# Two heads in one 32-row block of keys in the matrix-memory phase

**Trace summary.** How to read it: one execution, slowest core, us unless ns; L and a number is a source line. 1 busy time by engine, 2 the same in 40 slices (tenths; PEclk the granted TensorE clock), 3 DMA queues, 4 the chain that set the end, 5 groups by cost and what they waited for, 6 DMA issues and landing times. The chain is left out here.

```text
span 2195.7 us, 29224 instructions
## 1 busy us (share of the span) xinstructions
PE 1848.8 (84%) x8076; PEld 1236.8 (56%) x8076; DVE 1612.8 (73%) x3598; ACT 1250.5 (57%) x2280; POOL 1192.5 (54%) x1040
## 2 busy tenths in 40 slices
PE   7799999977899999677787888668888699968888
PEld 4677777755677777233342433336665365656666
DVE  5757677753666766489899899978888455656887
ACT  5457666642666766576565765426665433415665
POOL 1336556541455656377887878835555123433555
PEclk9779999969999999899999999889998699978999
DMA  6023333300332333111111121202221000002223
GB/s 162 1 77 108 110 97 107 115 12 10 103 109 101 105 109 99 39 59 68 58 68 58 58 68 68 67 30 83 84 85 40 1 1 0 1 1 70 81 82 116
DMA packets 82950, 148.82 MB, mean 68 GB/s; under 512 B 14983, under 2 KB 22404, under 8 KB 82820
## 3 DMA queue, kind: packets, MB, share of 16 engines
q1 hardware_dynamic: 82820, 147.32, 21.0%
HBM read 143.60 MB, written 3.67 MB: 67 GB/s over the span
## 5 line engine op out<-in xcount | busy, mean ns | idle before, releaser
L892 POOL TENSOR_TENSOR mlp_hl<-mlp_h,mlp_hh 128x512 fp32r<-128x512 f32 x416 | 536.2, 1291 | 431.6 <-ACT mlp_hh L838 415.8
L838 ACT ACTIVATE mlp_hh<-mlp_h 128x512 fp32r<-128x512 f32 x416 | 261.5, 629 | 237.6 <-PE bank L910 114.8
L908 PE MATMUL bank<-mlp_xh,f_hi 128*128 128x512 f32 x800 | 334.6, 418 | 40.8 <-DVE mlp_h L772 18.8
L1762 POOL TENSOR_TENSOR ssm_dbu<-ssm_du,ssm_bs 128x512 f32<-128x512 f32 x256 | 317.7, 1271 | 62.5 <-DVE ssm_st L1665 31.9
L760 DVE SCALAR_TENSOR_TENSOR bank<-bank,bu_sb,mlp_sil 128x512 f32<-128x512 f32 x256 | 193.6, 756 | 171.0 <-ACT mlp_sil L850 164.5
L910 PE MATMUL bank<-mlp_xh,f_lo 128*128 128x512 f32 x800 | 319.1, 399 | 0.0
L909 PE MATMUL bank<-mlp_xl,f_hi 128*128 128x512 f32 x800 | 318.4, 398 | 0.0
L772 DVE TENSOR_TENSOR mlp_h<-bank,mlp_wb 128x512 f32<-128x512 f32 x384 | 265.5, 691 | 24.3 <-DVE bank L760 7.1
L1964 PE MATMUL bank<-ssm_sc,ident 128*128 128x512 f32 x512 | 271.1, 656 | 1.0 <-DVE ssm_sc L1677 1.0
L1864 ACT ACTIVATE bank<-ssm_delta,ssm_negA 128x512 f32<-128x512 f32 x256 | 171.2, 688 | 137.7 <-DVE ssm_st L1665 136.5
L908 PEld LDWEIGHTS bank<-mlp_xh,f_hi 128*128 128x128 f32 x800 | 153.2, 192 | 93.4 <-DVE mlp_h L772 29.1
(11 more groups left out here) (427 smaller groups left out, 3409.5 us busy)
## 6 DMA issues: line engine op xcount, KB each, us to landing
mlp_wb<-mlp_rows SPq DMA_DIRECT2D x512, 128.0 KB, 2.9
ssm_bs<-ssm_rows SPq DMA_DIRECT2D x64, 512.0 KB, 3.5
mlp_wb<-mlp_rows SPq DMA_DIRECT2D x128, 256.0 KB, 3.1
X<-in_L_attn_a_x SPq DMA_DIRECT2D x4, 512.0 KB, 5.8
out<-X SPq DMA_DIRECT2D x8, 256.0 KB, 3.7
st<-in_L_ffn_w SPq DMA_DIRECT2D x3, 512.0 KB, 4.8
mlp_rows<-mlp_wT SPq DMA_DIRECT2D x16, 64.0 KB
ssm_cw<-in_L_attn_a_conv_w SPq DMA_DIRECT2D x1, 512.0 KB, 3.5
```

The costliest lines, as they stand in the source:

```text
L838: nc.scalar.activation(D["hh"][:, b, :], D["h"][:, b, :], ACT.Copy).then_inc(m_hh, 1)
L892: nc.gpsimd.tensor_tensor(D["hl"][:, b, :], D["h"][:, b, :], D["hh"][:, b, :].bitcast(FP32), ALU.subtract).then_inc(m_hl, 1)
L908: nc.tensor.matmul(dst, weights(k, q, 0), hi, start=start, stop=False)
L1762: G.tensor_tensor(D["dbu"][:, u % DBU_RING, :], D["du"][:, c % 2, blk, :], D["bs"][:, g % 2, n % GROUP, :], ALU.mult).then_inc(s_dbu, 1)
```

**Starting point.**

| what | value |
|---|---|
| median of 3 executions | 2203.8 us |
| profiled execution, its time | 2197.4 us |
| profiled execution, its span | 2195.7 us |
| PE busy in the span | 1848.8 us (84%) |
| DVE busy | 1612.8 us (73%) |
| ACT busy | 1250.5 us (57%) |
| POOL busy | 1192.5 us (54%) |
| mean granted PE clock | 0.927 |
| first and last product of scores (L2490) | 1745.9 and 1946.1 us |

**Reference program.**

```python
q = (x @ Wq).reshape(b, s, H, DHQK).transpose(0, 2, 1, 3)
k = (x @ Wk).reshape(b, s, H, DHQK).transpose(0, 2, 1, 3)
v = (x @ Wv).reshape(b, s, H, DHV).transpose(0, 2, 1, 3)
...
lfc = cumsum(log_sigmoid(f_pre))
log_D = lfc[..., :, None] - lfc[..., None, :] + i_pre[..., None, :]   # causal, else -inf
m = max(log_D, axis=-1)
Dmat = exp(log_D - m)
scores = einsum('bhsd,bhtd->bhst', q, k) / sqrt(8)
C = scores * Dmat
n = maximum(abs(sum(C, axis=-1)), exp(-m))
h = einsum('bhst,bhtd->bhsd', C / (n + 1e-6), v)
```

**Modification.** Head g*4+r now lives in block r, in rows g*8 to g*8+7 (g is 0 or 1), so all keys fit one tile. The two tiles of queries stay, each holding only its own group's heads and zeros elsewhere. A product of scores for block r takes both query tiles as its moving side, 256 columns. The state product is one matmul of 136 columns in place of two of 68. There are three `pre` blocks per chunk in place of four, the state is renewed by one DVE instruction in place of two, `kw` is made by two POOL instructions in place of one, and the decay is spread by 4 products in place of 8. The semaphore counts follow.

```diff
-            ("qT", [P, 2, 2, W], FP32), ("kT", [P, 2, 2, W], FP32), ("v1", [P, 2, MH, 32], FP32), ("oT", [P, 2, 2 * P], FP32),
-            ("k", [P, 2, MH * MQK], FP32), ("kw", [P, 2, MH, 32], FP32), ("D", [P, 2, MH * P], FP32),
+            ("qT", [P, 2, 2, W], FP32), ("kT", [P, 2, W], FP32), ("v1", [P, 2, MH, 32], FP32), ("oT", [P, 2, 2 * P], FP32),
+            ("k", [P, 2, MH * MQK], FP32), ("kw", [P, 2, P], FP32), ("D", [P, 2, MH * P], FP32),
...
                     pre(0, 0, k)
             weights(0, 0, 0)
             scores(0, 0, 0)
-            pre(1, 1, 1)
-
...
                     mid(c, par, b)
                     if any_ahead:
                         scores(*ahead)
-                    if b < NB - 1:
-                        if not is_last:
-                            pre(c + 1, 1 - par, (0, 2, 3)[b])
-                    elif far:
-                        pre(c + 2, par, 1)
+                    if b < PRES and not is_last:
...
-                    nc.vector.tensor_copy(D["qk_pad"][:, k, :, :].rearrange("p g (h d) -> p (g h) d", d=32)[:, :, 0:MQK],
-                                          ml_qk_w[:, k, :].rearrange("p (h d) -> p h d", d=MQK))
+                    of_block = D["qk_pad"][:, :, :].rearrange("p n (r x) -> p n r x", x=32)
+                    for g in range(2):
+                        nc.vector.tensor_copy(of_block[:, 1 if k else 2 * g, :, g * MQK:(g + 1) * MQK],
...
                 nc.vector.tensor_scalar(D["later"][:, :], D["later"][:, :], -1.0, None, ALU.mult)
                 nc.vector.tensor_copy(D["ind"][:, :].rearrange("p (h g) -> p g h", g=2), D["indf"][:, :].rearrange("p (g h) -> p g h", g=2))
-                nc.vector.tensor_copy(D["heads"][:, :, :].rearrange("p g (h d) -> p (g h) d", d=32),
-                                      D["head"][:, :, None].to_broadcast([P, MH, 32])).then_inc(g_const, 1)
+                of_block = D["heads"][:, :].rearrange("p (r x) -> p r x", x=32)
+                nc.vector.tensor_copy(of_block[:, :, 0:MQK], D["head"][:, 0:4, None].to_broadcast([P, 4, MQK]))
+                nc.vector.tensor_copy(of_block[:, :, MQK:32], D["head"][:, 4:8, None].to_broadcast([P, 4, 32 - MQK])).then_inc(g_const, 1)
...
                                          1e-6 if dst == "eT" else 0.0, None, ALU.add)
-            e.wait_ge(g_turn, 6 + 2 * NB)
+            e.wait_ge(g_turn, 6 + NB)
             V.tensor_copy(D["decay"][:, :].rearrange("p (c x) -> p x c", c=CHUNKS),
-                          banks[6][:, 0:2 * NB * CHUNKS].rearrange("p (x c) -> p x c", c=CHUNKS)).then_inc(g_const, 1)
...
-                for g in range(2):
-                    last = V.scalar_tensor_tensor(D["S"][:, b, g, :], D["S"][:, b, g, :],
-                                                  D["decay"][:, bass.ds(c * (2 * NB) + (g * NB + b), 1)],
-                                                  D["um"][:, k, g * 4 * MV1:(g + 1) * 4 * MV1], ALU.mult, ALU.add)
-                last.then_inc(g_state, 1)
+                V.scalar_tensor_tensor(D["S"][:, b, :, :], D["S"][:, b, :, :], D["decay"][:, bass.ds(c * NB + b, 1)],
+                                       D["um"][:, k, :].rearrange("p (g x) -> p g x", g=2), ALU.mult, ALU.add).then_inc(g_state, 1)
...
                 e.wait_ge(g_o, u + 1)
-                nc.gpsimd.tensor_tensor(D["kw"][:, k, :, 0:MQK], D["k"][:, k, :].rearrange("p (h d) -> p h d", d=MQK),
-                                        D["WT"][:, bass.ds(c * (NB * MH) + b * MH, MH), None].to_broadcast([P, MH, MQK]),
-                                        ALU.mult).then_inc(g_kw, 1)
+                for g in range(2):
+                    last = nc.gpsimd.tensor_tensor(
+                        D["kw"][:, k, :].rearrange("p (r x) -> p r x", x=32)[:, :, g * MQK:(g + 1) * MQK],
+                        D["k"][:, k, g * 4 * MQK:(g + 1) * 4 * MQK].rearrange("p (r d) -> p r d", d=MQK),
+                        D["WT"][:, bass.ds(c * (NB * MH) + (b * MH + g * 4), 4), None].to_broadcast([P, 4, MQK]), ALU.mult)
+                last.then_inc(g_kw, 1)
...
+                dst = D["qT"][:, par, k // 2, :] if k % 2 == 0 else D["kT"][:, par, :]
                 nc.scalar.activation(dst, TB[:, :], ACT.Copy, scale=1.0 if k % 2 == 0 else SCALE).then_inc(g_b0used, 1)
...
             def pre(c, par, k):
                 if not first(c):
-                    e.wait_ge(g_vkused, c * NB + ((2, 1, 3, 4)[k] - NB))
+                    e.wait_ge(g_vkused, c * NB + (k + 2 - NB))
                 if not (first(c) and k == 0):
                     e.wait_ge(g_b0used, pre_fill(c, k))
-                nc.tensor.matmul(TB[:, :].rearrange("p (b t) -> p b t", b=NB), D["qk_pad"][:, k % 2, k // 2, :],
...
 
-            for g in range(2):
-                for b in range(NB):
-                    at = (g * NB + b) * CHUNKS
-                    last = nc.tensor.matmul(banks[6][:, at:at + CHUNKS], D["heads"][32 * b:32 * (b + 1), g, :],
-                                            D["f"][32 * b:32 * (b + 1), :].rearrange("p (c t) -> p c t", t=P)[:, :, P - 1],
-                                            start=True, stop=True)
-
-                    last.then_inc(g_turn, 1)
-                    e.wait_ge(g_turn, 6 + g * NB + b + 1)
+            for b in range(NB):
+                at = b * CHUNKS
+                last = nc.tensor.matmul(banks[6][:, at:at + CHUNKS], D["heads"][32 * b:32 * (b + 1), :],
+                                        D["f"][32 * b:32 * (b + 1), :].rearrange("p (c t) -> p c t", t=P)[:, :, P - 1],
+                                        start=True, stop=True)
+
+                last.then_inc(g_turn, 1)
+                e.wait_ge(g_turn, 6 + b + 1)
             e.wait_ge(g_const, 4)
...
+                    e.wait_ge(g_b0used, pre_fill(c, PRES - 1) + 1)
                 for pair in ((2, 3), (0, 1)):
                     if pair[0] == 0:
                         e.wait_ge(g_oTused, u)
                         e.wait_ge(g_um, u)
-                    for g, r in ((g, r) for g in range(2) for r in pair):
+                    for r in pair:
                         at = slice(32 * r, 32 * (r + 1))
-                        last = nc.tensor.matmul(SB[r][:, g * P:(g + 1) * P], D["kT"][at, par, g, cols],
-                                                D["qT"][at, par, g, cols], start=True, stop=True)
+                        last = nc.tensor.matmul(SB[r][:, 0:2 * P].rearrange("p (g t) -> p g t", g=2), D["kT"][at, par, cols],
+                                                D["qT"][at, par, :, cols], start=True, stop=True)
                 last.then_inc(g_s, 1)
...
                 e.wait_ge(g_kw, u + 1)
-                for g in range(2):
-                    last = nc.tensor.matmul(SB[1][:, 2 * P + g * 4 * MV1:2 * P + (g + 1) * 4 * MV1],
-                                            D["kw"][:, k, g * 4:(g + 1) * 4, :].rearrange("p h d -> p (h d)"),
-                                            D["v1"][:, k, g * 4:(g + 1) * 4, 0:MV1], start=True, stop=True)
-                last.then_inc(g_oT, 1)
+                nc.tensor.matmul(SB[1][:, 2 * P:2 * P + n].rearrange("p (h d) -> p h d", h=MH), D["kw"][:, k, :],
+                                 D["v1"][:, k, :, 0:MV1], start=True, stop=True).then_inc(g_oT, 1)
```

More of the change, by code:

```diff
@@ L186, in build @@
             ("lnm", [P, 2, SUP, 2], FP32), ("lnv", [P, 2, SUP], FP32), ("lnr", [P, 2, SUP], FP32),
-            ("brows", [2, P], FP32), ("bcols", [P, 2], FP32), ("if_pad", [P, 2, 32], FP32), ("qk_pad", [P, 2, 2, P], FP32),
-            ("ones", [P, P], BF16), ("indf", [P, MH], FP32), ("ind", [P, MH], BF16), ("head", [P, MH], FP32), ("heads", [P, 2, P], FP32), ("blocks", [P, 4], FP32),
+            ("brows", [2, P], FP32), ("bcols", [P, 2], FP32), ("if_pad", [P, 2, 32], FP32), ("qk_pad", [P, 3, P], FP32),
+            ("ones", [P, P], BF16), ("indf", [P, MH], FP32), ("ind", [P, MH], BF16), ("head", [P, MH], FP32), ("heads", [P, P], FP32), ("blocks", [P, 4], FP32),
             ("causal", [P, P], BF16), ("later", [P, 2], FP32), ("restart", [P, NT], FP32),
@@ L194, in build @@
             ("WT", [P, CHUNKS * NB * MH], FP32), ("RT", [P, CHUNKS * NB * MH], FP32), ("eT", [P, CHUNKS * NB * MH], FP32),
-            ("decay", [P, CHUNKS * 2 * NB], FP32), ("S", [P, NB, 2, 4 * MV1], FP32),
+            ("decay", [P, CHUNKS * NB], FP32), ("S", [P, NB, 2, 4 * MV1], FP32),
             ("xc", [P, 2, W], FP32), ("ac", [P, 2, P], BF16), ("bm", [P, 2, MH, P], BF16),
-            ("qT", [P, 2, 2, W], FP32), ("kT", [P, 2, 2, W], FP32), ("v1", [P, 2, MH, 32], FP32), ("oT", [P, 2, 2 * P], FP32),
-            ("k", [P, 2, MH * MQK], FP32), ("kw", [P, 2, MH, 32], FP32), ("D", [P, 2, MH * P], FP32),
+            ("qT", [P, 2, 2, W], FP32), ("kT", [P, 2, W], FP32), ("v1", [P, 2, MH, 32], FP32), ("oT", [P, 2, 2 * P], FP32),
+            ("k", [P, 2, MH * MQK], FP32), ("kw", [P, 2, P], FP32), ("D", [P, 2, MH * P], FP32),
```

(53 more changed lines are left out.)

**Outcome.** The kernel now needs 0.5% less time.

The changed kernel takes 2187.5 us (median of 17 executions, 2181.97 to 2199.44) against 2198.43 us of the kernel before in the same comparison (17 executions, 2186.11 to 2215.46): a ratio of 0.995, 95% interval 0.9932 to 0.9968, some 7 to 15 us less.

What follows compares the result with a forecast made beforehand. The prediction took PE to bound the loop over the 32 units. Its terms, 2203.8 + 1.5 (scores) - 5.5 (state) - 8 (fourth block), gave 2191.8 us, stated as 2191, with 8 chances in 10 for 2178 to 2200 us.

Steps and rivals of the forecast that it cites:

- PE is the limit of the loop: Loop over 32 units: PE busy 24.62 of 26 us, DVE next at 15.88; only shortening PE's own work counts.
- half a microsecond: State product over 32 units: perhaps 0.5 us less than the 6 us gain, where PE waits for DVE anyway.
- Scores: half the products, the same columns, no gain, perhaps a loss of 1.5 us: Score products: records halve, 2048 columns stay; no gain, coarser overlap loses 0 to 3 us, say 1.5 us.
- the way to the other side: Scores: 256-column products stop overlapping other rows, 2.25 us for 1.27, 31 us more, 2222 us; slower by over 0.5%: 0.06.
- State: 0.2 us a unit, 5.5 us in all: State product: full loads set the pace; two loads take about 0.46 us for 0.66; 6 us less perhaps 0.5.
- The fourth block: 8 us: One block product per chunk goes, about 1.07 us of PE's time each; seven of eight lie in the loop: 8 us.
- double the price: Fourth block: one of the seven loop products lies in the slow-clock start, at perhaps double the price.
- The second POOL instruction for the weighted keys lies off PE's path: Second kw instruction: 0.29 us more on POOL, which sat idle 2.89 us before it; off PE's path.
- The single state update on DVE is off PE's path: State update on DVE: falls from 0.48 us to about 0.3 us, off PE's path.

**Why the prediction was right, and which of its terms were not.**

The kernel became faster by 0.5% (ratio 0.995, interval 0.9932 to 0.9968), 2187.5 us against 2198.43 us. The main cause is the fourth block: one of four block products per chunk of the matrix-memory loop is gone from the path, together with ScalarE's copy of it, which had held the bank that the turns of the output need. A unit's length is read here from one state product's start to the next, a chunk's over its four units. With both put back into the changed kernel the last unit of each chunk went from 5.82 to 6.57 us, and the start of the loop, at half clock, from 12.2 to 14.3 us: 0.75 us for each of 6 chunks and some 2.1 us once, 6.6 us. The state product made by one matmul in place of two comes second.

- *PE is the limit of the loop.* Right on average (22.86 us busy of 24.4 after), but not in every unit. In the second unit of a chunk PE waits 0.97 us for DVE, in the third 0.26 us for POOL, in the fourth 0.31 us for DVE's gated output. A shorter product gives its time only in units where PE sets the length. The prediction allowed half a microsecond for this over the whole loop; of the 5.1 us that the state product gave back to PE (0.16 us in each of 32 units) some 2.5 us didn't show.
- *Scores: half the products, the same columns, no gain, perhaps a loss of 1.5 us.* Right on the gain, and the loss didn't come: 41.7 us of PE over the loop both times; with the scores put back to 8 products the steady chunk of four units took 24.37 us, beside 24.35. The Trainium skill, "TensorE: Matmul & The Clock Gate", in "Part 3: Packing small matmuls", says that matmuls in different row groups run concurrently; the trace agrees, with 0.70 us for 4 records of 256 columns where two records of 512 columns over the full array take 1.12 us. So the way to the other side, that products of 256 columns would no longer overlap (31 us more), didn't come about.
- *State: 0.2 us a unit, 5.5 us in all.* The price was close: PE is held for 0.43 us in place of 0.59 us, 0.16 us less. The term was still too large. With two products again only the first and the last unit of a chunk grew, by 0.16 us each; the two units that wait for DVE and POOL took it in. 0.33 us a chunk is 2.6 us over eight. Against the kernel before it is more, because the wait for POOL in the third unit came with the change. With that wait gone the third unit took 5.68 us with one state product, and 5.86 us in a kernel with two, in which the scores and the fourth block were put back as well. Counted there too, and in the first chunk, where no unit waits in this way, the state product is worth some 3.6 us up to the last chunk.
- *The fourth block: 8 us.* Measured 6.6 us, and in the steady chunks not for the reason given. The prediction took the whole time of the product on PE, 1.07 us. Put back alone, the product lengthened the unit by just 0.39 us, as DVE's work on the scores runs meanwhile. The other 0.37 us came with ScalarE's copy, which the prediction left out. At the half-clock start the forecast of double the price held: 2.1 us.
- *The second POOL instruction for the weighted keys lies off PE's path.* Wrong. It was judged by POOL's idle time of 2.89 us before it in the second unit. In the third unit it stands right behind a 5.43 us power on POOL, and DVE starts a product of 0.69 us just ahead of the second; the second then takes 0.77 us in place of 0.24 us, and PE waits. Made by one instruction, the chunk falls from 24.35 to 24.01 us, all of it in the third unit. From chunk to chunk this unit lost between nothing and 0.44 us, 1.4 us in all up to the last chunk. The Trainium skill, "SBUF — State Buffer", in "SBUF: two separate sides", says that a DVE operation with two SBUF inputs and a GpSimd operation that reads SBUF exclude each other for a whole instruction. The trace agrees: DVE's product has two such inputs, and the POOL instruction ends 0.1 us after it.
- *The single state update on DVE is off PE's path.* Not in the second unit, which waits for DVE: the update went from 0.48 to 0.35 us, and the unit from 6.95 to 6.81 us. That the one caused the other is argued; no run put the two updates back. With the other parts undone and the single update kept, the unit took 6.83 us.

Sum, against the kernel before and up to the last chunk: the fourth block 6.6 us, the state 3.6 us, DVE's update 0.8 us (0.14 us in each of six chunks), less 1.4 us for the second POOL instruction: 9.6 us, against 10.3 us read from the two loops and 11 us (7 to 15) measured. The terms may not be added as the experiments give them one by one: with 2.6 us for the state the sum misses what POOL's wait hides. The forecast was 12 us less (its sum is 2191.8 us, which it gives as 2191). That it came so near is in part luck. Its terms for the block and the state were too large, by 1.4 and 1.9 us, and it had no gain for DVE's update; and the 1.5 us that it allowed for a loss on the scores, which didn't come, stood where POOL's 1.4 us were missing.

With the block and its copy, two state products, 8 products of scores and one POOL instruction all put back, and the two-head blocks kept, the units took 5.87, 6.83, 5.86 and 6.75 us, beside 5.86, 6.95, 5.87 and 6.74 us before: in the loop the layout itself moves nothing. The whole time of that kernel was still 5.4 us under that of before (ratio 0.9969, 0.9937 to 1.0), which the loop doesn't explain.

What stays open: 0.7 us between the sum and the loop, those 5.4 us, and why PE's clock fell once between the first and the last chunk in one execution and twice in the other. Over the profiled kernels such falls showed no pattern with the edits (none there with the weighted keys by one instruction, one of 17 us with the fourth block and its copy; in the last chunk it was at half for a part of the time in every one), and one of 6.8 us costs 3 us, as much as the terms argued over here.

**What to carry to other kernels.**

Cut a steady loop of a trace into its units, start to start of one landmark product, and ask of each unit which engine ends it. An engine that is 95% busy over the loop may set only half of the units, and a saving pays only in those. When an operation is removed, count what it held (a bank, until its copy is done) as well as its own length; when one is split in two, look at the place where the engine is latest, not at where it idles. And when parts are undone one at a time, ask whether one part's wait hides what another gives: here the wait for POOL hid 0.18 us of the state's saving in the third unit.

**What the runs showed of the hardware.**

- Products in different 32-row blocks overlap with 256 columns as well as with 128: 0.70 us for 4 records, 0.71 us for 8, both for 1024 columns in all, where two records of 512 columns over the full array take 1.12 us.
- At the same 272 columns in all, an fp32 state product with full weight loads took less time in fewer records: 4 loads with 68 columns each hold PE for 0.59 us (the loads alone 0.52 us), 2 loads with 136 columns each for 0.43 us (the loads 0.30 us). Whether the loads or another cost of each record set this was not separated.
- A POOL instruction of 0.24 us took 0.77 us when a two-input product of 0.69 us on DVE started just ahead of it.
